# Transformer block with experts on 8 cores: one zero product in place of the early ones, another load order, and 12 instead of 8 of 16 expert units copied by ScalarE

**Profile.** One profiled execution on the slowest core, in us unless ns is written; L12 is line 12 of the kernel. 1 busy time (PEld: TensorE's weight loads), 2 busy tenths in 40 slices (PEclk: granted clock), 3 DMA queues, 4 the chain that ended last, 5 costly groups with the idle time before them and its releaser, 6 DMA issues.

```text
span 78.6 us, 2016 instructions; the slowest of 8 cores (75.6 to 78.6 us)
## 1 busy us (share of the span) xinstructions
PE 72.5 (92%) x687; PEld 53.8 (68%) x690; DVE 58.7 (75%) x256; ACT 41.0 (52%) x117; POOL 29.5 (38%) x47
## 2 busy tenths in 40 slices
PE   1999978999999989999999898999999999999970
PEld 0335653588464649556799641999899999999860
DVE  4591656627569968898954377799999999889960
ACT  6710794175969999999731113350943166515000
POOL 6000003902019991001995254039282505555000
PEclk9999995555589999999955589999999999999999
DMA  0979989999999994000000000000000000010001
GB/s 16 194 189 218 285 254 346 344 348 290 255 312 388 366 329 177 10 0 0 4 8 0 0 0 0 0 8 0 0 0 0 8 0 0 0 40 2 4 0 33
DMA packets 3381, 8.71 MB, mean 111 GB/s; under 512 B 779, under 2 KB 1644, under 8 KB 3116
## 3 DMA queue, kind: packets, MB, share of 16 engines
q1 hardware_dynamic: 3084, 8.45, 35.2%
q10 hardware_dynamic: 288, 0.14, 0.9%
HBM read 8.46 MB, written 0.13 MB: 109 GB/s over the span
## 4 chain that ended last, share of the span: by engine, by line
PE 77%; ACT 14%; issue 3%; DVE 3%; ACTq 0%; DVEq 0%
PE bank L642 14%; ACT probs L523 7%; PE bank L887 6%; PE bank L870 5%; PE bank L872 5%; PE bank L889 5%; PE bank L888 5%; PE bank L871 5%; PE bank L829 4%; PE bank L836 4%; PE bank L767 3%; PE bank L822 3%; PE bank L780 3%; ACT pT_high L529 2%; ACT q_g L510 2%
## 5 line engine op out<-in xcount | busy, mean ns | idle before, releaser
L362 POOL TENSOR_TENSOR rstd<-mv,neghalf 128x1 f32<-128x1 f32 x10 | 5.8, 586 | 25.2 <-DVE mv L1194 25.1
L642 PE MATMUL bank<-idle 128*128 128x512 bf16 x33 | 12.1, 499 | 2.2 <-DVE idle L1009 1.7
L391 POOL TENSOR_TENSOR hide_low<-hide 128x512 bf16<-128x512 f32 x8 | 8.6, 1075 | 13.1 <-ACT hide L568 13.1
L568 ACT ACTIVATE hide<-bank,vec_sb 128x128 f32<-128x128 f32 x32 | 9.0, 360 | 5.7 <-PE bank L872 3.1
L887 PE MATMUL bank<-w_sb,hide 128*128 128x128 bf16 x64 | 11.6, 218 | 0.1
L889 PE MATMUL bank<-w_sb,hide_low 128*128 128x128 bf16 x64 | 11.6, 219 | 0.0
L888 PE MATMUL bank<-w_low,hide 128*128 128x128 bf16 x64 | 11.6, 217 | 0.0
L870 PE MATMUL bank<-hT,w_sb 128*128 128x128 bf16 x64 | 11.6, 221 | 0.0
L872 PE MATMUL bank<-hT,w_low 128*128 128x128 bf16 x64 | 11.6, 220 | 0.0
L871 PE MATMUL bank<-hT_low,w_sb 128*128 128x128 bf16 x64 | 11.6, 217 | 0.0
L523 ACT ACTIVATE probs<-negs,negmax 128x128 f32<-128x128 f32 x32 | 10.2, 393 | 0.8 <-DVE negmax L1247 0.8
(11 more groups left out here) (199 smaller groups left out, 166.3 us busy)
## 6 DMA issues: line engine op xcount, KB each, us to landing
w_sb<-in_experts SPq DMA_DIRECT2D x8, 512.0 KB, 16.5
bias_sb<-in_bias SPq DMA_DIRECT2D x2, 1024.0 KB, 12.1
mat_sb<-in_mats SPq DMA_DIRECT2D x1, 580.0 KB, 17.4
mat_sb<-in_mats SPq DMA_DIRECT2D x1, 288.0 KB, 5.2
mat_sb<-in_mats SPq DMA_DIRECT2D x1, 256.0 KB, 5.6
mat_sb<-in_mats SPq DMA_DIRECT2D x1, 192.0 KB, 5.3
sml_sb<-in_smls SPq DMA_DIRECT2D x1, 192.0 KB, 15.9
mat_sb<-in_mats SPq DMA_DIRECT2D x1, 160.0 KB, 3.1
```

The costliest lines, as they stand in the source:

```text
L568: ins = act.activation(hide[:, slot, col], P[n % UP_BANKS][:, col], ACT.Relu, bias=vec("exp_b1", e * FC + c, 1))
L642: pe.matmul(bank[:, :], idle[:, 0:128], idle[:, :], start=True, stop=True)
```

**Old kernel.**

| | us |
|---|---|
| time, median of 3 runs | 80.48 (79.88 to 80.95) |
| time of the profiled execution | 80.56 |
| span of its slowest core (6) | 78.6 |
| spans of the other seven cores | 75.6 to 76.3 |

**Computes.**

```python
# L0: pairs of features turned by theta and phi
out = stack([x0*ct + x1*st, -x0*st + x1*ct, x2*cp + x3*sp, -x2*sp + x3*cp], -1)
# L1: adapter, one of 16 experts chosen per batch item
hidden = gelu(x @ down_W.T + down_b)
hidden = where(valid, hidden @ expert_W[idx].T + expert_b[idx], hidden) + domain_emb[idx]
x = layernorm(hidden @ up_W.T + up_b + x) * ln_gamma + ln_beta
# L2: layernorm, scaled and shifted by products of a timestep embedding; 16 heads of 8,
# scores plus an attention bias of 16x128x128 per item, masked softmax; then a
# feed-forward of 512 with x*sigmoid(1.702 x)
# L3: two norms, scale and shift from a style network (subject_ids), then 8 experts, top 2:
gates = top2(softmax(h @ router_w));  hid = relu(h @ exp_w1[e] + exp_b1[e])
y = sum_e gates[e] * (hid @ exp_w2[e] + exp_b2[e]);  out = x + y
```

**Change tried.**

1. TensorE: the fillers at the start (14 + 4), ahead of `style_third` (3) and `style_products` (2), ahead of `project_qk(0)` (1) are gone; one filler, now with the wait for its zero tile, stands ahead of `project_qk(0)`. Later there are 2 behind `turn_context(0)`, 1 behind `turn_context(1)`, 5 behind `turn_style(0)`, none among the expert units: 9 in all instead of 36.
2. `HIDDEN_ON_ACT`: units 0 to 2, 4 to 6, 8 to 10, 12 to 14 are copied by ScalarE, every fourth by VectorE. Who makes the low part stays.
3. The bias columns of `vecs` behind `down_b` move into `mats`; `W_ada`, `Wk`, `Wq`, `Wv` and they are one load (467 KB, semaphore `s_mid`). SyncE loads `vecs` first; `down_w` and `down_w_turned` (32 KB) get a load of their own from ScalarE. Expert 4's weights go ahead of the second attention bias, the late tables behind experts 2, 6 and 5.
4. All lists are in another order.

```diff
-HIDDEN_ON_ACT = "AD" * E
+HIDDEN_ON_ACT = "AAADAAADAAADAAAD"
...
-            sp.dma_start(mat_sb[:, 0:SELECT], mats[:, 0:SELECT]).then_inc(s_select, 16)
-            sp.dma_start(mat_sb[:, SELECT:MID], mats[:, SELECT:MID]).then_inc(s_early, 16)
+            sp.dma_start(vec_sb[:, :], vecs).then_inc(s_head, 16)
             sp.dma_start(sml_sb[0:A + 1, 0:SML_STYLE], smls[0:A + 1, 0:SML_STYLE]).then_inc(s_sml, 16)
+            sp.dma_start(x_sb[:, :], xT).then_inc(s_x, 16)
             sp.dma_start(sml_sb[:, SML_STYLE:SML_LATE], smls[:, SML_STYLE:SML_LATE]).then_inc(s_style, 16)
+            sp.dma_start(mat_sb[:, EARLY:MID], mats[:, EARLY:MID]).then_inc(s_early, 16)
+            sp.dma_start(mat_sb[:, MID:OUTER], mats[:, MID:OUTER]).then_inc(s_mid, 16)
             sp.dma_start(mat_sb[:, OUTER:LATE], mats[:, OUTER:LATE]).then_inc(s_outer, 16)
-            sp.dma_start(vec_sb[:, HEAD:], vecs[:, HEAD:]).then_inc(s_vec, 16)
-            sp.dma_start(mat_sb[:, MID:PROJ], mats[:, MID:PROJ]).then_inc(s_mid, 16)
             sp.dma_start(mask_sb[:, :], mask).then_inc(s_mask, 16)
-            sp.dma_start(mat_sb[:, PROJ:OUTER], mats[:, PROJ:OUTER]).then_inc(s_proj, 16)
             sp.dma_start(w_sb[:, 1, :], experts[1]).then_inc(s_w[1], 16)
             sp.dma_start(bias_sb[:, 0, :, :], bias[0]).then_inc(s_bias[0], 16)
             sp.dma_start(w_sb[:, 3, :], experts[3]).then_inc(s_w[3], 16)
+            sp.dma_start(w_sb[:, 4, :], experts[4]).then_inc(s_w[4], 16)
             sp.dma_start(bias_sb[:, 1, :, :], bias[1]).then_inc(s_bias[1], 16)
             sp.dma_start(w_sb[:, 0, :], experts[0]).then_inc(s_w[0], 16)
+            sp.dma_start(w_sb[:, 2, :], experts[2]).then_inc(s_w[2], 16)
+            sp.dma_start(w_sb[:, 6, :], experts[6]).then_inc(s_w[6], 16)
+            sp.dma_start(w_sb[:, 5, :], experts[5]).then_inc(s_w[5], 16)
             sp.dma_start(sml_sb[:, SML_LATE:], smls[:, SML_LATE:]).then_inc(s_sml_late, 16)
-            sp.dma_start(w_sb[:, 2, :], experts[2]).then_inc(s_w[2], 16)
-            sp.dma_start(w_sb[:, 4, :], experts[4]).then_inc(s_w[4], 16)
             sp.dma_start(mat_sb[:, LATE:], mats[:, LATE:]).then_inc(s_late, 16)
...
# GpSimd
+            inverse_root(1, 0)
             inverse_root(0, 1)
-            inverse_root(1, 0)
...
             weights_low(0)
-            weights2_low(0)
             weights_low(1)
-            weights2_low(2)
             weights_low(2)
             weights_low(3)
+            weights_low(4)
+            weights_low(5)
+            weights2_low(0)
             inverse_root(2, 0)
             style_gamma()
-            weights_low(4)
             residual_b2(0)
-            weights_low(5)
             weights_low(6)
+            weights2_low(2)
+            weights_low(7)
             inverse_root(3, 0)
...
# ScalarE
+            load_select()
+            sine_table()
+            load_down()
+            sines()
+            embedding_exp()
+            style_row_out()
+            adapter_hidden(0)
             gelu_table()
-            load_head()
-            load_x()
-            sines()
-            style_row_out()
-            sine_table()
-            adapter_hidden(0)
             adapter_hidden(1)
             style_first_out()
-            embedding_exp()
             style_second_out()
             style_third_out()
+            exp_table()
             style_out()
             style_log()
             queries(0)
...
# TensorE
-            first_filler(14)
-            filler(P[0], 4)
             select_bias()
+            select_weights()
             style_row()
-            select_weights()
+            combined_weights()
+            style_first()
             adapter_down(0)
-            style_first()
-            combined_weights()
             adapter_down(1)
             adapter_residual(0)
+            adapter_residual(1)
             adapter_up(0)
             style_second()
-            adapter_residual(1)
             adapter_up(1)
-            filler(P[0], 3)
             style_third()
-            filler(P[0], 2)
+            embedding_products()
             style_products()
-            embedding_products()
             turn_normed(0)
             output_product()
-            filler(P[2], 1)
+            idle_ready()
             project_qk(0)
             project_vr(0)
             scores(0)
...
             turn_context(0)
-            transposes(5)
+            filler(P[0], 2)
             attention_out(0)
...
             turn_context(1)
-            filler(P[0], 2)
+            filler(P[0], 1)
             attention_out(1)
+            ff_bias(2)
+            turn_style(0)
             filler(P[0], 5)
-            turn_style(0)
-            ff_bias(2)
-            filler(P[0], 1)
             turn_ff(1)
-            filler(P[0], 2)
             ff_up(2)
             router(0)
             expert_up(0)
             expert_up(1)
+            ff_down(2)
             expert_up(2)
-            ff_down(2)
             expert_up(3)
             expert_down(0)
-            filler(P[7], 1)
+            expert_up(4)
+            expert_up(5)
+            expert_up(6)
...
# VectorE: keys(0), weights2_low(1) stay ahead of the attention;
# picked_weights, passed_hidden, selected_out, hidden_ones now stand ahead of down_turned
+            values_low(0)
+            weights2_low(3)
+            maxima(0, 0)
             modulated(1)
-            maxima(0, 0)
             maxima(1, 0)
```

More of the change, by code:

```diff
@@ L103, in vec, with mat @@
             return vec_sb[0:rows, VEC[n][0] + j:VEC[n][0] + j + (VEC[n][1] if w is None else w)]
-        def mat(n, j=0, w=None):
-            return mat_sb[:, MAT[n][0] + j:MAT[n][0] + j + (MAT[n][1] if w is None else w)]
+        def mat(n, j=0, w=None, rows=128):
+            return mat_sb[0:rows, MAT[n][0] + j:MAT[n][0] + j + (MAT[n][1] if w is None else w)]
         def sml(n, rows, j=0, w=None):
@@ L537, in ff_in @@
                 act.wait_ge(s_tr3, b + 1)
-                act.activation(h2T[:, b, :], CHAIN[b][:, 0:S], ACT.Identity, scale=vec("g2"), bias=vec("beta2")).then_inc(s_h2, 1)
+                act.activation(h2T[:, b, :], CHAIN[b][:, 0:S], ACT.Identity, scale=mat("g2"), bias=mat("beta2")).then_inc(s_h2, 1)
             def gate(f):
@@ L548, in style_in @@
                 act.wait_ge(s_tr4, b + 1)
-                act.activation(h3T[:, b, :], CHAIN[b][:, 0:S], ACT.Identity, scale=vec("ln_g"), bias=vec("ln_b")).then_inc(s_h3, 1)
+                act.activation(h3T[:, b, :], CHAIN[b][:, 0:S], ACT.Identity, scale=mat("ln_g"), bias=mat("ln_b")).then_inc(s_h3, 1)
             def route_exp(b):
@@ L590, in _ @@
             exps(1, 1)
-            queries(1)
             turned_high(0)
             exps(0, 2)
+            queries(1)
             turned_high(1)
@@ L604, in _ @@
             exps(1, 5)
+            exps(0, 6)
             turned_high(4)
-            exps(0, 6)
             context_turned(0)
@@ L623, in _ @@
             hidden(0)
+            hidden(1)
+            hidden(2)
+            hidden(4)
+            style_in(1)
+            hidden(5)
             gates_turned(0)
-            hidden(2)
-            style_in(1)
-            hidden(4)
             hidden(6)
@@ L630, in _ @@
             hidden(8)
+            hidden(9)
             hidden(10)
             hidden(12)
+            hidden(13)
             hidden(14)
@@ L642, in filler, with idle_ready @@
                     pe.matmul(bank[:, :], idle[:, 0:128], idle[:, :], start=True, stop=True)
-            def first_filler(times):
+            def idle_ready():
                 pe.wait_ge(p_idle, 1)
-                filler(P[5], times)
+                filler(P[5], 1)
             def style_row():
@@ L986, in _ @@
             expert_up(9)
+            expert_up(10)
             expert_down(6)
-            expert_up(10)
             expert_up(11)
@@ L1411, in bias_added @@
                 dve.wait_ge(s_ya, b + 1)
-            hidden_ones()
-            idle_zeros()
             select_zeros()
@@ L1438, in _ @@
             down_sines()
-            passed_hidden()
+            selected_out()
+            hidden_ones()
             down_turned()
-            selected_out()
             turn_cosines(0)
+            turn_cosines(1)
+            idle_zeros()
+            timestep_embedding()
             turn_matrix(0)
+            embedding_inverse()
             combined_out()
-            turn_cosines(1)
             turn_matrix(1)
-            query_bias()
             adapter_stats(0)
+            embedding_out()
             moments(0, 0)
             centred(0)
+            scaled(0)
+            plain_stats(0)
             adapter_stats(1)
-            scaled(0)
+            query_bias()
+            moments(1, 0)
+            modulation()
             moments(0, 1)
-            timestep_embedding()
-            plain_stats(0)
-            embedding_inverse()
-            moments(1, 0)
-            embedding_out()
+            plain_normed(0)
```

(22 more changed lines are left out.)

213 lines of the change are left out of this document (95 added, 118 removed).

**Effect.** Run time went down by 3.9%.

| | before | after |
|---|---|---|
| time, median (us) | 80.59 (79.88 to 80.95, 4 runs) | 77.06 (76.74 to 77.31, 4 runs) |
| ratio | | 0.961, 95% interval 0.952 to 0.969 |
| profiled execution (us) | 80.56 | 76.74 |
| span of its slowest core (us) | 78.6 (core 6) | 74.8 (core 5) |

The forecast was 76.8. The page of after, core 5: busy times, the granted clock in 40 slices, and three of its groups.

The account below looks back on a forecast made before the run. The prediction saw waits behind zero products at the start, a mid clock dip on the slowest core, and TensorE-bound expert units. Gains of 3.3 + 0 + 0.4 = 3.7 us from 80.56 gave 76.86, 76.8 against the median; range 74.4 to 79.6.

Parts of the forecast that it names:

- The start, "3.3 us earlier": From the start to the first attention maxima: these come at 19.3 instead of 22.62 us, 3.3 us earlier.
- 4.1 us from the statistics to x2T: Item 0's norms: 6.58 us before, less 2.03 for zero products and 0.55 for an inverse root; x2T at 14.7.
- Attention to the router, "0": First maxima to router: same work in another order, late fillers standing in gaps, so the 3.3 us carry through unchanged.
- forecast A: Whole kernel: 76.8 us, with some core still showing a clock dip in the middle; chance 0.52.
- rival B: Middle of the kernel: no core has a clock dip, all end like die 0's, 74.1 us; chance 0.14.
- Expert units, "+0.4": Expert units: removing two fillers of 0.22 us from a TensorE-bound stretch gains 0.4 us; the moved copies count 0.
- bound by TensorE and nothing else: Expert units: TensorE busy 3.99 of 4.00 us at full clock sets the pace, 22.6 us for 16 units.
- The named risk, ScalarE late with its copies: First expert units: ScalarE's copies might come late where three `expert_up` stand together, costing up to 1.5 us.
- The rule against it: Start until scores: activity releases the lower clock, so without the early zero products the new kernel runs slow there.
- rival D: From `scores(0)`: clock does not rise, 1.6 us more per step; four slow steps give 83.2 us; chance 0.12.
- C: Before the router: early gain lost through late GpSimd (`inverse_root(2,0)`, slack 1.4 us) or style chain; 78.9 us; chance 0.22.

Follow-up runs that it names:

- 2: Kernel after with 17 more zero products, 18 in all, at the start again, their zero tile written first: 77.02 us, ratio 0.954.
- 7: a_order with the 456 KB weight load split in two and the outer weights loaded between: 75.39 us, ratio 0.932.
- b_no_start: Kernel before with the 18 zero products at the start cut to 1 and the 3 and 2 ahead of the style products removed: 79.62 us, no ratio.
- 9: Kernel after without the 2 zero products behind `turn_context(0)`, the other 6 late ones kept: 78.34 us, no ratio.
- 8: Kernel after without its 8 late zero products: 81.91 us, no ratio.
- 10: a_order without the 5 zero products behind `turn_style(0)`, the other 3 kept: 77.82 us, ratio 0.958.
- 11: Kernel before with 2 more zero products behind `turn_context(0)`: 80.7 us, no ratio.
- 12: Kernel before with TensorE's calls from `scores(5)` to `context(5)` in the order of after, its two fillers included: 80.75 us, ratio 0.999.
- 3: Kernel before with only the copies changed, ScalarE taking 12 of 16 units: 79.81 us, ratio 0.988.
- a_order: Kernel after with two moves in VectorE's list, `mixture_low(1)` ahead of `hidden_low(5)` and `gated_sum(4)` ahead of `hidden_low(7)`: 75.23 us, ratio 0.936.
- 5: Kernel after with GpSimd's low part of units 6 and 8 cut to 64 of 512 columns, the rest left out: 75.38 us, ratio 0.936.

**Why the total was right and all three of its terms missed.**

*The start, "3.3 us earlier".* It was 2.4. The statistics began at 10.63 for a forecast of 10.6, and from x2T to the maxima it took 4.7 us (15.55 to 20.23), as forecast 4.6. The term that was mis-sized lies between: 4.1 us from the statistics to x2T were forecast, core 5 took 4.92 (x2T at 15.55 instead of 14.7). The forecast counted no load here; on core 5 the style product waited 0.94 us for its weights. Where none is late the stretch is 4.1 us, as forecast (2, 7).

That the 4.1 is met there is in part luck. It was 6.58 less 2.03 for five zero products and 0.55 for an inverse root. In b_no_start, without these zero products, the stretch is 5.07 or 5.08 us on every core: 1.5 less on core 6, 0.6 on the median one, and not 2.03. The lists gave the other 1.0, more than the 0.55. Part of it shows in b_no_start, core 0: the inverse root that `nrm1b` needs is through at 12.76, but item 1's statistics, held up by `adapter_up(1)`, stand ahead of it on VectorE.

```profile
13.33 0.30 DVE L1185 BATCH_NORM_STATS2 st<-bank 128x6 f32<-128x128 f32 x1 [0.82 <-PE bank L694]
13.83 0.35 DVE L1214 SCALAR_TENSOR_TENSOR nrm1b<-nrm,rstd,mat_sb 128x128 f32<-128x128 f32 x1 [0.20 <-issue]
```

That the zero products are 0.75 to 0.85 us of the median core's gain is shown from both sides (1, 2). How the earlier statistics (11.65 in b_no_start, 10.50 in after) split between loads and lists was not taken apart.

*Attention to the router, "0".* Right on the median core (0.1), wrong on the one that sets the time: 2.3 us. The step that failed is "some core still has a dip in the middle", on which forecast A differed from rival B. B's condition came true in the profiled execution; its price, 74.1, did not, since it stood on the other two terms. With the measured ones it is 74.1 + 0.75 (start, median core) + 1.3 (experts) = 76.15; die 0 of after is at 73.9 + 1.96 = 75.9, and the slowest core 0.9 above it.

What removes the dip is half answered. The late fillers are needed: the two behind `turn_context(0)` on some cores (9), the five behind `turn_style(0)` on all (8, 10). The prediction counted them as "0" and should have priced their absence: about 2 us for the five (10). They are not sufficient: before with the two more (11), and with TensorE's order too (12), keeps the dip. The start fillers are not its cause (1), the copies neither (3). Which part of after's other lists (VectorE, ScalarE, GpSimd, TensorE's places of the five and of `turn_style(0)`) does the rest stays open.

*Expert units, "+0.4".* Wrong in sign: -0.9. Three things go into it. The copies, taken as 0, are a gain of 0.6 in before's order (3): "bound by TensorE and nothing else" failed, since TensorE stood 1.1 us in pauses that its busy time does not show. Of the two zero products among the units, taken as 0.4, no run shows a gain by itself: b_act12, which has them, and a_order, which has none, both take 25.10. And what the forecast did not look at, VectorE's new order beside GpSimd's, costs 1.5: two collisions of 0.82 and 0.84 us. 0.6 - 1.5 = -0.9. The named risk, ScalarE late with its copies, did not come. Made short on GpSimd's side (5) or passed by in VectorE's list (6), the stretch is 25.10, near the 25.3 that the forecast meant, but by way of the copies and not of the zero products.

*The rule against it.* That the clock would be low from the start to the scores held, and cost what the forecast took. The pair of L766 is 1.71 us at 18.37, 0.98 at 20.71, 0.86 from 21.91 on: after one slow step and a mild second the clock was up, against the 2.3 further slow steps from which rival D decides. The Trainium skill, TensorE: Matmul & The Clock Gate, What's actually happening, has activity release the lower clock; the trace agrees, as the scores did it without 18 products ahead of them. C, with the gain lost before the router, did not come: the median core has all of it at the first `expert_up` (2.65 of 2.55). `inverse_root(2,0)`, C's danger, was not late: GpSimd stood 3.33 us idle ahead of it and waited for VectorE. After, core 5:

```profile
35.33 0.55 POOL L358 TENSOR_TENSOR rstd<-mv,neghalf 128x1 f32<-128x1 f32 x1 [3.33 <-DVE mv L1186]
```

**What to carry to other kernels.**

Where the time is that of the slowest of eight cores, split a forecast by core: a change of 1.8 us on the median core was 3.8 here, because a dip that hits one to four cores of eight is paid in full, and a change that spread it to all cost nothing (12). When an order is rewritten, look for short VectorE instructions that will begin just behind a long one of GpSimd, and for what stands behind them; moving two calls brought 1.5 us. A TensorE that is busy all the time by the profile may still pause: look at the starts of its products. Price a zero product by taking it out: at the start 22 of them cost 0.75 us, and five late ones save about 2.

**What the runs showed of the hardware.**

The granted clock reads 1.00 from the first slice in after, though the pair of L766 at 18.37 takes 1.71 us and the same pair 0.86 from 21.91. The same holds for before's first 5 us, where zero products took longer than later ones. So "clock 1.000" in the view of the cores did not mean full clock from the start. In these runs a low stretch shows in it only where the clock had been up before, as in a_early18's line; so mean clocks of before (0.954) and after (1.000) must not be compared.

A VectorE instruction of 0.29 us took 1.10 or 1.11 beside GpSimd, on all eight cores, and the idle column names the VectorE instruction, not GpSimd: only its duration against that of its twin gives it away.

One and the same issue by SyncE (L310, 128 KB) took between 0.56 and 1.69 us on the eight cores of one execution of after, and every later issue is moved by it. What makes it long is not known.
